# Two routing gates of an audio tower: four buffers in place of two, products two tiles behind the transposes, low parts two tiles behind

## The chip, the cores and the metric

The kernel runs on one core of one Trainium2 chip. The metric is the device time of one execution in microseconds (us), lower is better. The kernel before takes 1582.01 us, the median of three runs (1581.81 to 1584.39).

The core has five engines with a queue each, which run side by side and order themselves by semaphores: TensorE (PE, with the weight loads listed apart as PEld), VectorE (DVE), ScalarE (ACT), GpSimd (POOL) and SyncE (SP, which issues DMAs). An instruction that waits holds up everything behind it in its own queue.

## The reference, cut to what matters

The whole is a small tower over 2048 tokens of 256 features: block statistics make the tokens, then attention, a mixture of experts, a second attention, a second mixture of experts. The change touches the two gates, that is the step ahead of each mixture of experts, in which every token is normalised and scored against 8 experts:

```python
h = h + _L0_ffn_ref(_layernorm(h, axis=-1), ...)     # first mixture
h = h + _L1_attn_ref(_layernorm(h, axis=-1), ...)
h = h + _L1_ffn_ref(_layernorm(h, axis=-1), ...)     # second mixture

# first gate                                          # second gate
scores = sigmoid(xf @ gate_w.T)                       logits = xt @ gate_w
biased = scores + expert_bias                         probs = softmax(logits)
_, sel = top_k(biased, 2)                             topw, topi = top_k(probs, 2)
```

Behind the gate every expert computes on the same normalised tokens, so the gate stage also has to leave them behind turned (features down the partitions), which is what the expert matmuls read. For the second mixture the kernel keeps each number as two bf16 parts, a high part and the rest (the low part), once as rows of tokens and once turned.

## The kernel before, in words

**Stages.** `build` (line 2440) runs the stages one after the other: statistics, projection, attention 0, gate 0 (`stage_gate`, line 949), shared and routed experts 0, attention 1, and `stage_moe1` (line 1996), which begins with gate 1 and goes on to the routing, the shared ("base") expert and the routed experts. Each stage is a block with one program per engine; no engine starts a stage before all have left the one before.

**Tiles.** A gate goes through 16 tiles of 128 tokens (`NT`). `over` (line 133) writes out the first tiles and puts the rest into a hardware loop whose turn handles `per` tiles, here 2; for both gates tiles 0 to 3 are written out and the loop turns 6 times. The object `a` that a step gets has the tile number `a.t`, its place in the turn `a.k` and `a.b = a.k % 2`, which picks one of two buffers. `a.at(-1)` is the tile before.

**Gate 0, by engine, for a tile.** VectorE: `centre` (`normalise`, line 637) writes the normalised tokens `xn`. TensorE: `transposes` (line 1015, the instruction is on line 1019) turns both halves of 128 features into a PSUM bank `ps_x`. ScalarE: `take` (line 1002, instruction on line 1006) copies the bank to `xt` in SBUF. TensorE: `logits` (instruction on line 1025) multiplies `xt` with the gate's 8 columns, 2 matmuls that the engine runs as 4 passes, into its 8 columns of `ps_g`. GpSimd: `keep` (line 995) copies `xt` into the big `xT` that the experts read. TensorE's order is transposes of tile t, then products of tile t-1.

**Gate 1, by engine, for a tile.** VectorE: `centre`, as before. ScalarE: `high` (line 2255) writes the high part of `xn` as bf16 rows. GpSimd: `low` (line 2119) subtracts it from `xn` and writes the low part. TensorE: `tokens` (line 2146) transposes `xn` into `ps_x`, whose two banks are lent by the experts (`ps_u[1][2]`, shown as g_u, and `ps_m`, shown as g_m). ScalarE: `take` copies the bank twice, to `xt` as f32 (line 2260) and to `xT` as bf16, the turned high part (line 2261). VectorE: `low_turned` (line 2323) subtracts that from the bank and writes the turned low part. TensorE: `logits` (line 2152). The order in the queues is written out by hand:

```python
gate(a) on TensorE:  tokens(a);  logits(a.at(-1))
gate(a) on ScalarE:  high(a);    take(a)
gate(a) on VectorE:  centre(a);  low_turned(a.at(-1))
```

**Waits for free buffers** stand in front of the writers as `wait(engine, semaphore, a.t - 1)`: in gate 1 `centre` waits until the tile two back is transposed and its low part written, `tokens` until `low_turned` of the tile two back is through, `take` until its products are.

**Behind gate 1.** When all products are there (semaphore `g_ps` at 16), GpSimd clears a tile and VectorE starts the routing; TensorE waits for the last `low_turned` (semaphore `kept` at 16) and goes on with 12 base units, an up product of 66 matmuls (line 2181) and a down product of 17 (line 2192) each, beside which the routing and the dispatch of token rows run. Then come 39 routed blocks of the same two products, whose weights are loaded block by block, and 4 more base units.

Of the kernel before, what the change touches and what calls it, by code (L numbers as in the profile page):

```python
# [948 lines left out]
def stage_gate(K, name, experts, route, xT, later=()):  # L949
# [8 lines left out]
    with ExitStack() as ctx:  # L958
# [26 lines left out]
        def _(pool):  # L985
# [4 lines left out]
            def keep(a):  # L990
# [3 lines left out]
                src = xt[:, a.b, :].rearrange("p (c m) -> p c m", c=DC)  # L994
                pool.tensor_copy(out=xT[:, :, ds(a.t * P, P)], in_=src).then_inc(S["kept"], 1)
            over(pool, 0, NT, keep)

        @block.scalar
        def _(act):
            root_norm(K, act, norm)  # L1000

            def take(a):
                act.wait_ge(S["xT_ps"], a.t + 1)
                wait(act, S["g_ps"], a.t - 1)
                wait(act, S["kept"], a.t - 1)
                act.activation(xt[:, a.b, :], ps_x[a.b][:, 0:D], ACT.Copy).then_inc(S["xt_ready"], 1)
            over(act, 0, NT, take)
# [4 lines left out]
        def _(pe):  # L1012
            pe.wait_ge(loaded, 16)

            def transposes(a):
                pe.wait_ge(S["xn_ready"], a.t + 1)
                wait(pe, S["xt_ready"], a.t - 1)
                for c in range(DC):
                    last = pe.transpose(ps_x[a.b][:, c * P:(c + 1) * P], xn[:, a.b, c * P:(c + 1) * P], K.ident[:, :])
                last.then_inc(S["xT_ps"], 1)  # L1020

            def logits(a):
                pe.wait_ge(S["xt_ready"], a.t + 1)
                for c in range(DC):
                    last = pe.matmul(ps_g[:, ds(a.t * E, E)], xt[:, a.b, c * P:(c + 1) * P], wg[:, c, :],
# [3 lines left out]
            def step(a):  # L1029
                transposes(a)  # L1030
                logits(a.at(-1))
            transposes(tile(0))
            over(pe, 1, NT, step)
            logits(tile(NT - 1))

        @block.vector
        def _(dve):
# [9 lines left out]
            over(dve, 0, NT, centre)  # L1047
# [948 lines left out]
def stage_moe1(K, xT, plan, slots, weights):  # L1996
# [21 lines left out]
    with ExitStack() as ctx:  # L2018
# [6 lines left out]
        xn, xt = sb("xn", [P, 2, D]), sb("xt", [P, 2, D])  # L2025
# [16 lines left out]
        ps_x = [ps_u[1][2], ps_m]  # L2042
# [66 lines left out]
        def _(pool):  # L2109
# [5 lines left out]
            def low(a):  # L2115
# [3 lines left out]
                pool.tensor_tensor(out=plan.rows[:, ds(a.t, 1), D:2 * D], in0=xn[:, a.b:a.b + 1, :], in1=plan.rows[:, ds(a.t, 1), 0:D],  # L2119
                                   op=ALU.subtract).then_inc(S["lo_ready"], 1)  # L2120
            over(pool, 0, NT, low)
# [19 lines left out]
        def _(pe):  # L2141
            def tokens(a):
                pe.wait_ge(S["xn_ready"], a.t + 1)
                wait(pe, S["kept"], a.t - 1)
                for c in range(DC):
                    last = pe.transpose(ps_x[a.b][:, c * P:(c + 1) * P], xn[:, a.b, c * P:(c + 1) * P], K.ident[:, :])  # L2146
                last.then_inc(S["xT_ps"], 1)

            def logits(a):
                pe.wait_ge(S["xt_ready"], a.t + 1)  # L2150
                for c in range(DC):
                    last = pe.matmul(ps_g[:, ds(a.t * E, E)], xt[:, a.b, c * P:(c + 1) * P], wg[:, c, :],  # L2152
# [372 lines left out]
```

## Time and profile before

| | |
|---|---|
| median of three runs | 1582.01 us |
| the profiled execution: time | 1585.29 us |
| the profiled execution: span from first to last instruction | 1583.4 us |
| TensorE busy | 1328.8 us, 84% of the span |
| weight loads busy | 1085.7 us, 69% |
| VectorE busy | 1149.3 us, 73% |
| ScalarE busy | 722.3 us, 46% |
| GpSimd busy | 607.3 us, 38% |
| mean granted TensorE clock | 0.934 |

The profile is of one execution. Its rows give an instruction or a merged run of equal ones: when it starts, how long it is busy, its engine, the line of the kernel and the operation with what it writes and reads; in square brackets the idle time of its engine just before, and what ended it. "PEclk" is the granted TensorE clock as a share of full speed. A matmul is listed by its moving operand, a weight load (PEld) by the stationary one, and the two overlap. The first group of rows below is the view that sums busy time over a stretch: start and end, its length, then for each engine the busy us with the number of instructions, the granted clock, the busy share of the DMA engines and GB/s.

### The profile page before, as it was taken

Reading aid. Unit: us, or ns where it says so; the run is one execution under the profiler, and the core shown is the slowest. Engines: PE = TensorE matmul, PEld = TensorE weight load, DVE = VectorE, ACT = ScalarE, POOL = GpSimd, SP = SyncE. Lnnn points to the kernel's source line nnn. Section 1 sums busy time; section 2 is a strip of 40 time slices with the busy share of each in tenths; the row PEclk is TensorE's granted clock in tenths of the full one; section 3 lists DMA queues with packets and bytes.
Section 4 is the critical chain, followed back from the end, with each engine's and each line's share of the span. In section 5 each row is a group of like instructions: output and inputs, shape, how many; then the busy total and the mean of one; then the engine's idle time right before and its main releaser. Section 6 shows DMA issues by size and latency. Waiting matters only on the chain. (4 is left out here: it accounts for less than half of the span.)

```text
span 1583.4 us, 32514 instructions
## 1 busy us (share of the span) xinstructions
PE 1328.8 (84%) x11238; PEld 1085.7 (69%) x11238; DVE 1149.3 (73%) x2463; ACT 722.3 (46%) x1355; POOL 607.3 (38%) x384
## 2 busy tenths in 40 slices
PE   2999888968886877675888889888887899999996
PEld 2877777856766454343566666766676798999996
DVE  7999995557884469895787887887864655666566
ACT  3665664624542246554354544535433433434442
POOL 0000000135551049994676666666642360111110
PEclk9999999989996899987899999999987899999999
DMA  5242450000000213437222313122111156999985
GB/s 215 107 160 107 159 170 3 1 0 2 0 0 19 92 46 107 140 97 195 96 95 81 110 63 127 63 83 107 64 64 57 66 226 236 413 420 419 419 359 171
DMA packets 62612, 212.18 MB, mean 134 GB/s; under 512 B 13072, under 2 KB 40560, under 8 KB 47184
## 3 DMA queue, kind: packets, MB, share of 16 engines
q1 hardware_dynamic: 59136, 201.92, 34.2%
q0 software_dynamic: 3408, 9.38, 1.5%
q8 instruction: 40, 0.66, 0.2%
q14 instruction: 28, 0.23, 0.0%
HBM read 174.49 MB, written 36.78 MB: 133 GB/s over the span
## 5 line engine op out<-in xcount | busy, mean ns | idle before, releaser
L1791 PE MATMUL b_ps_f<-wb,b_xb 128*128 128x512 bf16 x576 | 145.8, 402 | 14.2 <-POOL b_xb L1670 12.0
L450 PE MATMUL ps_mean<-x,diag 128*128 128x256 f32 x512 | 117.9, 390 | 46.5 <-ACT diag L409 46.5
L2181 PE MATMUL g_u<-g_xg,w_b 128*128 128x128 bf16 x2574 | 151.0, 220 | 1.4 <-issue 0.8
L2181 PEld LDWEIGHTS g_u<-g_xg,w_b 128*128 128x128 bf16 x2574 | 145.3, 98 | 9.4 <-issue 8.0
L450 PEld LDWEIGHTS ps_mean<-x,diag 128*128 128x128 f32 x512 | 98.6, 195 | 65.1 <-ACT diag L409 46.1
L2284 ACT ACTIVATE g_silu<-g_u 128x256 f32<-128x256 f32 x165 | 62.9, 384 | 167.0 <-PE g_u L2181 165.0
L1389 POOL TENSOR_TENSOR h<-h,e_rnd 128x512 f32<-128x512 f32 x64 | 133.0, 2114 | 8.6 <-ACT e_rnd L1445 8.6
L1722 ACT ACTIVATE b_fT<-b_ps_t 128x512 f32<-128x512 f32 x128 | 70.0, 592 | 126.6 <-PE b_ps_t L1802 126.0
L1664 POOL TENSOR_TENSOR b_feat<-b_feat,b_frec 128x2048 f32<-128x2048 f32 x32 | 124.7, 3899 | 0.0
L2136 POOL DMA_INDIRECT expert_outputs<-g_y,g_dest x39 | 37.5, 962 | 219.6 <-DVE g_dest L2364 209.7
L2192 PE MATMUL g_d<-w_b,g_hb 128*128 128x256 bf16 x935 | 113.4, 276 | 9.4 <-DVE h L2380 7.8
L1658 POOL TENSOR_TENSOR b_fold<-b_feat 128x1024 f32<-128x1024 f32 x32 | 75.2, 2349 | 118.9 <-ACT b_feat L1708 118.8
L458 PE MATMUL ps_var<-x,diag 128*128 128x256 f32 x512 | 113.2, 379 | 1.7 <-ACT x L414 1.7
L1791 PEld LDWEIGHTS b_ps_f<-wb,b_xb 128*128 128x128 bf16 x576 | 59.1, 103 | 77.8 <-issue 14.4
L458 PEld LDWEIGHTS ps_var<-x,diag 128*128 128x128 f32 x512 | 97.2, 190 | 15.3 <-ACT x L414 2.1
L500 POOL TENSOR_TENSOR shift<-shift,pos 128x256 f32<-128x256 f32 x1 | 0.7, 723 | 275.3 <-SPq L476 275.3
L2192 PEld LDWEIGHTS g_d<-w_b,g_hb 128*128 128x128 bf16 x935 | 90.2, 99 | 20.5 <-issue 7.1
L1708 ACT ACTIVATE b_feat<-b_feat 128x2048 f32<-128x2048 f32 x32 | 61.2, 1911 | 81.3 <-DVE b_feat L1911 81.3
L1687 POOL TENSOR_TENSOR b_halves<-b_whole,b_halves 128x1224 bf16<-128x1224 f32 x32 | 81.9, 2559 | 40.1 <-DVE b_feat L1925 40.1
L357 DVE CUSTOM_DVE_ANT_0 prod<-x,wproj 128x256 f32<-128x256 f32 x256 | 89.7, 419 | 10.2 <-DMA x<-in_x 10.1
L1820 PEld LDWEIGHTS b_ps_o<-b_v,b_sc 128*128 128x128 f32 x512 | 66.3, 199 | 32.9 <-issue 22.7
L1802 PE MATMUL b_ps_t<-ident,b_feat 128*128 128x128 f32 x512 | 73.2, 290 | 18.5 <-DVE b_feat L1925 18.3
(266 smaller groups left out, 3115.6 us busy)
## 6 DMA issues: line engine op xcount, KB each, us to landing
w_b<-expert_words SPq DMA_DIRECT2D x40, 2176.0 KB, 7.6
x<-in_x SPq DMA_DIRECT2D x16, 2048.0 KB
b_whole<-in_f_words SPq DMA_DIRECT2D x16, 1224.0 KB, 7.5
expert_words<-b_halves SPq DMA_DIRECT2D x32, 612.0 KB, 4.0
e_grow<-gates SPq DMA_DIRECT2D x8, 1024.0 KB, 4.7
g_xr<-slots SPq DMA_DIRECT2D x39, 130.0 KB, 9.7
slots<-zero SPq DMA_DIRECT2D x1, 4992.0 KB, 25.1
w_b<-expert_outputs SPq DMA_DIRECT2D x8, 512.0 KB, 7.2
```

The lines of the kernel that those rows point to most:

```text
L357: last = dve.tensor_tensor_reduce(out=prod[:, k, :], in0=x[:, a.k, k * D:(k + 1) * D], in1=wproj[:, :], scale=1.0, scalar=0.0, op0=ALU.mul ...
L450: last = pe.matmul(ps_mean[a.b][:, 0:D], diag[:, a.k, k * P:(k + 1) * P], x[:, a.k, k * D:(k + 1) * D], start=(k == 0), stop=(k == BLK - 1))
L458: last = pe.matmul(ps_var[a.b][:, 0:D], diag[:, a.k, k * P:(k + 1) * P], x[:, a.k, k * D:(k + 1) * D], start=(k == 0), stop=(k == BLK - 1))
L1389: pool.tensor_tensor(out=hs, in0=hs, in1=rnd[:, (n.k * NO + j) % 4, :], op=ALU.add).then_inc(S["added"], 1)
L1658: pool.tensor_tensor(out=fold[:, j, :, :], in0=f[:, :, 0:half], in1=f[:, :, half:F1], op=ALU.add).then_inc(S["folded"], 1)
L1664: pool.tensor_tensor(out=f, in0=f, in1=frec[:, s, :].rearrange("p (h a) -> p h a", a=1).broadcast_to([P, 2 * H1, F1]), op=ALU.mult).then_i ...
L1687: pool.tensor_tensor(out=halves[:, a.b, 1, cols], in0=whole[:, a.b, cols], in1=halves[:, a.b, 0, cols], op=ALU.subtract).then_inc(low_read ...
L1722: act.activation(fT[:, g % 2, j, :, :], ps_t[b][:, :].rearrange("p (h m) -> p h m", h=HG), ACT.Copy).then_inc(S["t_read"], 1)
L1791: last = pe.matmul(out[:, cols], xb[:, a.b, xh, c * P:(c + 1) * P], wb[:, wh, j, c, cols], start=(i == 0), stop=(i == len(parts) - 1))
L1802: last = pe.transpose(ps_t[b][:, i * P:(i + 1) * P], feat[:, a.b * 2 + j, g * HG + i, :, :].rearrange("p s f -> p (s f)"), K.ident[:, :])
L2181: last = pe.matmul(ps_u[n.b][i][:, j * SB:(j + 1) * SB], w(c0, P), x(xh, kc), start=(m == 0), stop=(m == len(parts) - 1))
L2192: last = pe.matmul(ps_d[:, 0:D], hb[:, n.b, hh, c, :], w(c0, D), start=(m == 0), stop=(m == len(parts) - 1))
```

## The change

Both gates get four buffers each for `xn`, `xt` and the PSUM banks `ps_x` (gate 1 borrows two more of the experts' banks), picked by `a.k` in a loop whose turn handles 4 tiles; the waits for a free buffer look four tiles back in place of two. TensorE's products of a tile come behind the transposes of the tile two later (before: one later). In gate 1 VectorE's `low_turned` also comes behind the `centre` of the tile two later (before: one later). Tiles 0 to 3 are still written out; the loops turn 3 times.

```diff
# stage_gate (gate 0)
-        xn = sb("xn", [P, 2, D])
-        xt = sb("xt", [P, 2, D])
+        xn = sb("xn", [P, 4, D])
+        xt = sb("xt", [P, 4, D])
-        ps_x = [ctx.enter_context(nc.psum_tensor(f"{name}ps_x{b}", [P, 512], F32)) for b in range(2)]
+        ps_x = [ctx.enter_context(nc.psum_tensor(f"{name}ps_x{b}", [P, 512], F32)) for b in range(4)]
...
-            over(pool, 0, NT, keep)
+            over(pool, 0, NT, keep, per=4)
...
-                wait(act, S["g_ps"], a.t - 1)
-                wait(act, S["kept"], a.t - 1)
-                act.activation(xt[:, a.b, :], ps_x[a.b][:, 0:D], ACT.Copy).then_inc(S["xt_ready"], 1)
-            over(act, 0, NT, take)
+                wait(act, S["g_ps"], a.t - 3)
+                wait(act, S["kept"], a.t - 3)
+                act.activation(xt[:, a.k, :], ps_x[a.k][:, 0:D], ACT.Copy).then_inc(S["xt_ready"], 1)
+            over(act, 0, NT, take, per=4)
...
             def step(a):
                 transposes(a)
-                logits(a.at(-1))
-            transposes(tile(0))
-            over(pe, 1, NT, step)
-            logits(tile(NT - 1))
+                logits(a.at(-2))
+            transposes(tile(0, 4))
+            transposes(tile(1, 4))
+            over(pe, 2, NT, step, per=4)
+            logits(tile(NT - 2, 4))
+            logits(tile(NT - 1, 4))
...
             def centre(a):
-                wait(dve, S["xT_ps"], a.t - 1)
-                normalise(K, dve, a, xn[:, a.b, :]).then_inc(S["xn_ready"], 1)
+                wait(dve, S["xT_ps"], a.t - 3)
+                normalise(K, dve, a, xn[:, a.k, :]).then_inc(S["xn_ready"], 1)
# stage_moe1 (gate 1)
-        xn, xt = sb("xn", [P, 2, D]), sb("xt", [P, 2, D])
+        xn, xt = sb("xn", [P, 4, D]), sb("xt", [P, 4, D])
-        ps_x = [ps_u[1][2], ps_m]
+        ps_x = [ps_u[1][2], ps_m, ps_u[1][0], ps_u[1][1]]
...
             def tokens(a):
                 pe.wait_ge(S["xn_ready"], a.t + 1)
-                wait(pe, S["kept"], a.t - 1)
+                wait(pe, S["kept"], a.t - 3)
...
             def gate(a):
                 tokens(a)
-                logits(a.at(-1))
+                logits(a.at(-2))
...
-            tokens(tile(0))
-            over(pe, 1, NT, gate)
-            logits(tile(NT - 1))
+            tokens(tile(0, 4))
+            tokens(tile(1, 4))
+            over(pe, 2, NT, gate, per=4)
+            logits(tile(NT - 2, 4))
+            logits(tile(NT - 1, 4))
...
             def take(a):
                 act.wait_ge(S["xT_ps"], a.t + 1)
-                wait(act, S["g_ps"], a.t - 1)
+                wait(act, S["g_ps"], a.t - 3)
...
-            over(act, 0, NT, gate)
+            over(act, 0, NT, gate, per=4)
...
             def centre(a):
-                wait(dve, S["xT_ps"], a.t - 1)
-                wait(dve, S["lo_ready"], a.t - 1)
+                wait(dve, S["xT_ps"], a.t - 3)
+                wait(dve, S["lo_ready"], a.t - 3)
...
             def gate(a):
                 centre(a)
-                low_turned(a.at(-1))
+                low_turned(a.at(-2))
...
-            centre(tile(0))
-            over(dve, 1, NT, gate)
-            low_turned(tile(NT - 1))
+            centre(tile(0, 4))
+            centre(tile(1, 4))
+            over(dve, 2, NT, gate, per=4)
+            low_turned(tile(NT - 2, 4))
+            low_turned(tile(NT - 1, 4))
```

## Rows read from the trace of the kernel before

**Rows 1.** Busy by stretch (gates 0, 1): length, PE, PEld, DVE, ACT, POOL, PEclk, DMA.

```profile
496.20:515.60 19.40, 19.34 (x96) 18.90 (x96) 5.97 (x15) 7.18 (x17) 6.51 (x16) 0.50 0.06 20
1211.70:1235.30 23.60, 20.20 (x96) 19.14 (x97) 12.82 (x31) 16.83 (x49) 10.74 (x16) 0.50 0.19 80
```

**Rows 2.** Timeline, gate 0: weight loads at the start and end.

```profile
496.18 0.71 PEld L1019 LDWEIGHTS f_ps_x<-ident,f_xn 128*128 128x128 f32 x4 [6.55 <-DMA f_bias<-in_f_gate_bias]
...
498.00 0.48 PEld L1019 LDWEIGHTS f_ps_x<-ident,f_xn 128*128 128x128 f32 x2
...
513.26 0.48 PEld L1019 LDWEIGHTS f_ps_x<-ident,f_xn 128*128 128x128 f32 x2
...
513.72 1.83 PEld L1025 LDWEIGHTS f_ps_g<-f_wg,f_xt 128*128 128x128 f32 x8
```

**Rows 3.** Timeline, gate 1: two tiles in the steady loop.

```profile
1222.53 0.43 DVE L637 TENSOR_SCALAR g_xn<-h,mv,rstd 128x256 f32 x1 [0.29 <-issue]
...
1223.09 0.29 PEld L2146 LDWEIGHTS g_u<-ident,g_xn 128*128 128x128 f32 x2 [0.58 <-issue]
...
1223.35 0.41 DVE L637 TENSOR_SCALAR g_xn<-h,mv,rstd 128x256 f32 x1
...
1223.90 0.38 ACT L2260 ACTIVATE g_xt<-g_u 128x256 f32<-128x256 f32 x1 [0.32 <-PE g_u L2146]
...
1224.08 0.48 PEld L2146 LDWEIGHTS g_m<-ident,g_xn 128*128 128x128 f32 x2
1224.18 0.38 ACT L2261 ACTIVATE xT<-g_u 128x256 f32 x1
...
1224.82 0.42 DVE L2323 TENSOR_TENSOR xT<-g_u,xT 128x256 f32 x1 [1.06 <-ACT xT L2261]
...
1225.14 0.67 POOL L2119 TENSOR_TENSOR plan_words<-g_xn,plan_words 128x256 f32 x1 [0.54 <-ACT plan_words L2255]
...
1225.53 0.44 DVE L637 TENSOR_SCALAR g_xn<-h,mv,rstd 128x256 f32 x1 [0.28 <-issue]
```

**Rows 4.** Timeline, gate 1: its first tiles.

```profile
1211.17 0.74 DVE L637 TENSOR_SCALAR g_xn<-h,mv,rstd 128x256 f32<-128x256 f32 x2
1211.70 0.21 PEld L2146 LDWEIGHTS g_u<-ident,g_xn 128*128 128x128 f32 x2 [5.53 <-issue]
...
1212.69 0.93 PEld L2152 LDWEIGHTS g_d<-wg,g_xt 128*128 128x128 f32 x4 [0.45 <-ACT g_xt L2260]
...
1213.06 0.43 DVE L2323 TENSOR_TENSOR xT<-g_u,xT 128x256 bf16<-128x256 f32 x1 [1.16 <-ACT xT L2261]
...
1213.40 0.67 POOL L2119 TENSOR_TENSOR plan_words<-g_xn,plan_words 128x256 bf16<-128x256 f32 x1 [0.43 <-ACT plan_words L2255]
1213.40 0.82 DVE L637 TENSOR_SCALAR g_xn<-h,mv,rstd 128x256 f32<-128x256 f32 x1
...
1214.27 0.29 PEld L2146 LDWEIGHTS g_u<-ident,g_xn 128*128 128x128 f32 x2 [0.65 <-DVE g_xn L637]
```

**Rows 5.** Timeline, gate 1: its last weight loads, the unit behind.

```profile
1233.08 0.48 PEld L2146 LDWEIGHTS g_m<-ident,g_xn 128*128 128x128 f32 x2
...
1233.54 1.83 PEld L2152 LDWEIGHTS g_d<-wg,g_xt 128*128 128x128 f32 x8
...
1235.28 5.56 PEld L2181 LDWEIGHTS g_u<-xT,w_b 128*128 128x128 bf16 x66
```

**Rows 6.** Timeline, after gate 1: TensorE around the first stall.

```profile
1256.90 3.39 PE L2192 MATMUL g_d<-w_b,g_hb 128*128 128x256 bf16 x17 [2.89 <-DVE h L2380]
...
1260.13 3.85 PE L2181 MATMUL g_u<-xT,w_b 128*128 x66
...
1263.81 2.02 PE L2192 MATMUL g_d<-w_b,g_hb 128*128 128x256 bf16 x17
```

**Rows 7.** Timeline, after gate 1: TensorE behind the second stall.

```profile
1313.50 3.03 PE L2192 MATMUL g_d<-w_b,g_hb 128*128 128x256 bf16 x17 [3.12 <-DVE h L2380]
...
1316.33 4.53 PE L2181 MATMUL g_u<-g_xg,w_b 128*128 128x128 bf16 x66
```

More of the change, by code:

```diff
@@ L1016, in transposes @@
                 pe.wait_ge(S["xn_ready"], a.t + 1)
-                wait(pe, S["xt_ready"], a.t - 1)
+                wait(pe, S["xt_ready"], a.t - 3)
                 for c in range(DC):
-                    last = pe.transpose(ps_x[a.b][:, c * P:(c + 1) * P], xn[:, a.b, c * P:(c + 1) * P], K.ident[:, :])
+                    last = pe.transpose(ps_x[a.k][:, c * P:(c + 1) * P], xn[:, a.k, c * P:(c + 1) * P], K.ident[:, :])
                 last.then_inc(S["xT_ps"], 1)
@@ L1024, in logits @@
                 for c in range(DC):
-                    last = pe.matmul(ps_g[:, ds(a.t * E, E)], xt[:, a.b, c * P:(c + 1) * P], wg[:, c, :],
+                    last = pe.matmul(ps_g[:, ds(a.t * E, E)], xt[:, a.k, c * P:(c + 1) * P], wg[:, c, :],
                                      start=(c == 0), stop=(c == DC - 1))
@@ L1043, in centre @@
             def centre(a):
-                wait(dve, S["xT_ps"], a.t - 1)
-                normalise(K, dve, a, xn[:, a.b, :]).then_inc(S["xn_ready"], 1)
-            over(dve, 0, NT, centre)
+                wait(dve, S["xT_ps"], a.t - 3)
+                normalise(K, dve, a, xn[:, a.k, :]).then_inc(S["xn_ready"], 1)
+            over(dve, 0, NT, centre, per=4)
             dve.wait_ge(S["g_ps"], NT)
@@ L2118, in low @@
                 K.hold(pool)
-                pool.tensor_tensor(out=plan.rows[:, ds(a.t, 1), D:2 * D], in0=xn[:, a.b:a.b + 1, :], in1=plan.rows[:, ds(a.t, 1), 0:D],
+                pool.tensor_tensor(out=plan.rows[:, ds(a.t, 1), D:2 * D], in0=xn[:, a.k:a.k + 1, :], in1=plan.rows[:, ds(a.t, 1), 0:D],
                                    op=ALU.subtract).then_inc(S["lo_ready"], 1)
-            over(pool, 0, NT, low)
+            over(pool, 0, NT, low, per=4)
             pool.wait_ge(S["g_ps"], NT)
@@ L2143, in tokens @@
                 pe.wait_ge(S["xn_ready"], a.t + 1)
-                wait(pe, S["kept"], a.t - 1)
+                wait(pe, S["kept"], a.t - 3)
                 for c in range(DC):
-                    last = pe.transpose(ps_x[a.b][:, c * P:(c + 1) * P], xn[:, a.b, c * P:(c + 1) * P], K.ident[:, :])
+                    last = pe.transpose(ps_x[a.k][:, c * P:(c + 1) * P], xn[:, a.k, c * P:(c + 1) * P], K.ident[:, :])
                 last.then_inc(S["xT_ps"], 1)
@@ L2151, in logits @@
                 for c in range(DC):
-                    last = pe.matmul(ps_g[:, ds(a.t * E, E)], xt[:, a.b, c * P:(c + 1) * P], wg[:, c, :],
+                    last = pe.matmul(ps_g[:, ds(a.t * E, E)], xt[:, a.k, c * P:(c + 1) * P], wg[:, c, :],
                                      start=(c == 0), stop=(c == DC - 1))
@@ L2254, in high @@
                 K.hold(act)
[L2255 removed]
+                act.activation(plan.rows[:, ds(a.t, 1), 0:D], xn[:, a.k:a.k + 1, :], ACT.Copy).then_inc(S["hi_ready"], 1)
             def take(a):
                 act.wait_ge(S["xT_ps"], a.t + 1)
[L2259 to L2261 removed]
+                wait(act, S["g_ps"], a.t - 3)
+                act.activation(xt[:, a.k, :], ps_x[a.k][:, 0:D], ACT.Copy).then_inc(S["xt_ready"], 1)
+                act.activation(xT[:, 0, :, ds(a.t * P, P)], ps_x[a.k][:, 0:D].rearrange("p (c m) -> p c m", c=DC),
                                ACT.Copy).then_inc(S["hiT_ready"], 1)
```

9 lines of the change are left out of this document (3 added, 6 removed).

## Prediction

> **What bounds the kernel now.** The table of busy time came first: two stretches, the first gate (gate 0) and the second (gate 1), both running 16 tiles through the same 96 matrix instructions on TensorE [rows 1]. Gate 0 takes 19.40 us and TensorE is busy 19.34 of them, with its weight loads at 18.90. Gate 1 takes 23.60 us for the same TensorE work, and TensorE is busy 20.20: 3.40 us of holes. So gate 0 is bound by TensorE already and gate 1 by something else. In both the granted clock is 0.50, the lower level of 1.2 GHz.
>
> Then the timeline of gate 0 for the price of a tile when TensorE never waits [rows 2]: the transposes of tile 2 start at 498.00 and those of tile 15 at 513.26, 13 tiles in 15.26 us, **1.174 us a tile**. From transposes (T) to the products (L) behind them are 513.72 - 513.26 = 0.46, so from L to the next T 0.71.
>
> Then the timeline of gate 1, two tiles of the steady loop [rows 3]. What comes back at the same place is `centre` of an even tile: 1222.53 and 1225.53, 3.00 us for two tiles, 1.50 each. The ring that makes the 3.00: centre(t) 1222.53 -> T(t) 1223.09 (0.56) -> ScalarE's first copy 1223.90 (0.81) -> its second copy 1224.18 (0.28) -> VectorE's `low_turned`(t) 1224.82 (0.64) -> the next even centre 1225.53 (0.71, of which 0.28 are the turn of the loop). No buffer closes it: VectorE's own order does, since low_turned(t) stands ahead of centre(t+2) in its queue. The odd tile's T at 1224.08 costs TensorE nothing, it follows at 0.99; the even one waits, and its weight load shows 0.58 us of idle.
>
> **The change, part by part.** No instruction is added or taken away on any engine: 32 transposes, 64 product halves, 16 centres, 16 or 32 copies stay. No DMA moves and SyncE's queue is the same. What changes is how far apart they stand, and the loops turn 3 times over 4 tiles instead of 6 times over 2.
>
> *Gate 0.* TensorE has 0.06 us of holes to give [rows 1]. The order changes at both ends: T(2) goes ahead of L(0), and L(13) falls behind T(15). Worked through: T(0) 496.18, T(1) and T(2) 0.46 each behind (the T to L distance, taken for T to T, which no steady row shows), L(0) about 497.55, T(3) 498.26, T(15) 12 x 1.174 later at 512.35, L(13) 0.46 behind. Products without transposes between them are 0.87 apart (half of 1233.54 to 1235.28 [rows 5]), so the stage's TensorE ends at 512.81 + 3 x 0.87 = 515.42. Today: 513.26 + 0.46 + 2 x 0.87 = 515.46. I take **0**. Bounds: 0.3 either way, if T to T costs 0.15 more or less than 0.46 and the ends shift likewise.
>
> *Gate 1, the steady part.* low_turned moves from one centre behind to two, so centre(t+3) is the first that stands behind low_turned(t). The ring keeps its price and covers three tiles: 3.00 / 3 = 1.00 a tile; with TensorE saturated, the load pair of T takes 0.48 instead of 0.29 (the odd and the even one), so about 0.2 more in the ring, 1.07. Both are under 1.174: TensorE becomes the bound, as in gate 0. ScalarE is busy 16.83 us with 49 instructions [rows 1], 1.05 a tile, and its copies overlap (1223.90 and 1224.18 start 0.28 apart at 0.38 each), so it fits. GpSimd has 10.74, 0.67 a tile. The four buffers must be there for the moved order (the wait for three tiles back is then always old), but by themselves they remove no wait that shows.
>
> *Gate 1, its start* [rows 4]. T(0) at 1211.70, T(1) behind it. The two centres take 0.74, so the third, now in front of low_turned(0), ends near 1212.3 and T(2) fills the 0.45 us in which TensorE waits for ScalarE before L(0) at 1212.69. L(0) slips to about 1212.85. But low_turned(0) stays at 1213.06, and centre(3) then takes the place of today's centre(2): 1213.40, with 0.82 us instead of 0.41, to 1214.22. So T(3) starts where T(2) starts now, at **1214.27**. TensorE stands still about 0.7 us there. Bounds: if centre(3) isn't held T(3) comes at 1213.6, 0.7 better; nothing in the rows makes it later.
>
> *Gate 1, its end* [rows 5]. T(15) at 1214.27 + 12 x 1.174 = 1228.36, then 0.46 and three products at 0.87: the first base unit's weight load at **1231.43**. Now it is at 1235.28. Gain **3.85 us**. Upper bound 4.6, with the start not held. Lower bound: nothing, if the ring isn't shortened.
>
> *Behind the gate.* The last product releases VectorE's routing, whose result releases the dispatch, and the base units run beside it. All of that starts with the gate's end and not at a fixed time, so it moves as a whole. What may not keep step is the clock: after two stalls TensorE runs slow for a while. The down products cost 3.39 us behind the first stall against 2.02 at full rate [rows 6], and 3.03, with 4.53 for the next up products against 3.85, behind the second [rows 7]: 1.4 and 1.7 us lost today. Where the clock comes back may fall differently, so I keep 1.0 us either way around the sum.
>
> **The sum.** 0 + 3.85 = 3.85 us. The profiled execution has a span of 1583.4 and a time of 1585.29; it would come to 1581.4. The median of three is 1582.01, 3.3 below the profiled one, so 1582.01 - 3.85 = **1578.2 us**, 0.24% faster.
>
> Two rules of the Trainium skill bear on it. The row first: GpSimd's subtraction runs 1213.40 to 1214.07 and the centre that starts with it takes 0.82 and ends 0.15 after it [rows 4]; the one at 1225.53 takes 0.44 and ends 0.16 behind the subtraction of 1225.14 [rows 3]. The Trainium skill, SBUF — State Buffer, section "SBUF: two separate sides", says that VectorE (in a mode that uses both ports) and GpSimd share a port pair as an exclusive lock, and that the later one is blocked until the other is through. By that rule, with which these rows agree, the closer packing could make every centre a blocked one; rival 1 prices it from these rows. Second row: gate 0 shows TensorE busy in 19.34 of 19.40 us at clock 0.50 to the end [rows 1]. The Trainium skill, TensorE: Matmul & The Clock Gate, Part 1, says that sustained activity releases the throttle; by that rule gate 1, once dense, would run at full rate. Rival 3 is that case; gate 0 speaks against it.
>
> **Rivals.**
> 1. *VectorE becomes the bound of gate 1, held by GpSimd.* Put together at TensorE's pace: GpSimd's subtraction starts 1.06 behind T of its tile (1224.08 to 1225.14) and low_turned 1.73 behind (1223.09 to 1224.82). With tiles 1.174 apart, centre(t+2) starts beside the subtraction of tile t and is through 0.15 behind it: 1.06 + 0.67 + 0.15 = 1.88 behind T(t), 0.47 ahead of T(t+2), which needs 0.13 between (1222.96 to 1223.09). It fits by 0.34 us. For: the held centre of 0.82, with low_turned 0.42 and the turn's 0.28 over four tiles: 1.31 a tile if nothing overlaps. Against: VectorE's starts do overlap (0.34 from the low_turned of 1213.06 to the centre of 1213.40, with 0.43 busy [rows 4]), and the 0.34 us of slack. At 1.31, 12 tiles cost 1.6 more: gain 2.2, **1579.8**.
> 2. *The clock gives it back: slower.* Place: the two stalls behind gate 1. If TensorE comes back to full rate one unit later at both, the first costs 1.7 more on the up products (5.56 at mostly low rate [rows 5] against 3.85) and 1.4 on the next down, the second 1.0 and 1.4: 5.5 in all, **1583.7**. It decides from 3.85 us of further loss. For: both stalls do sit on the path and end near a change of rate. Against: the same work precedes them at the same distances, so only the phase of the clock is new.
> 3. *TensorE at full rate in gate 1.* The bound is then the ring at about 1.0 a tile: 12 x 0.17 = 2.1 us more, **1576.1**.
> 4. *It doesn't do what it says.* If what holds the even centre is not the order but something else in the loop, the period stays 3.00 and the time **1582.0**. Against: each link of the ring shows its releaser (low_turned waits for ScalarE, 1.06 us [rows 3]).
>
> **How the numbers follow.** Forecast 0.66, rival 1 0.15, rival 2 0.04, rival 3 0.05, rival 4 0.10. A measurement of this kernel can tell about 0.2%, 3.2 us, from no change, so faster means below 1578.85. The forecast's 3.85 is only 0.7 above that mark, and the clock's 1.0 and the bounds of the start cut into it: I give it three of four for faster, 0.50, with rival 3 0.55, and a little of rival 1 0.57. Slower: rival 2 and a share of the clock's phase in rival 4, 0.05. Within: 0.38. Range: the forecast's own is 1576.6 to 1579.6; to hold 8 of 10 it goes up over rival 1 with the clock's 1.0 against it, 1580.9, and down to rival 3, 1575.6.
>
> **What would show it.** In the table by stretches: gate 0 at 19.4 us still, gate 1 at about 19.8, TensorE's holes in it under 1 us, all at the start. In the timeline: T of neighbouring tiles 1.17 apart in gate 1; one long centre near 1213.4; three products in a row at the end, then the base unit near 1231.4 after as many us before it as now. Distances of 1.25 or more with long centres speak for rival 1, durations of halves for rival 3, an unchanged 3.00 for rival 4. If gate 1 is shorter by 3.85 and the whole is not, the stalls behind it have grown: rival 2. The prediction is wrong if gate 0 gains or loses over 0.5 us.

## The result and the profile after

The changed kernel takes 1571.67 us, the median of four runs (1567.89 to 1574.58), against 1581.91 us (1581.38 to 1584.39, four runs) before: ratio 0.9931, 95% interval 0.9907 to 0.9954. The gain is 10.2 us where 3.85 were forecast; the time lies below the range. Its profiled execution has a time of 1574.58 us and a span of 1572.7 us.

First the stretches of both gates in the changed kernel, in the view of [rows 1]: start and end, length, busy us with instructions of PE, PEld, DVE, ACT and POOL, granted clock, DMA share, GB/s. The line below them is a part of attention 1, which lies between the gates and was not touched.

```profile
500.30:519.60 19.30, 19.13 (x96) 19.04 (x96) 5.90 (x16) 7.43 (x17) 6.44 (x16) 0.50 0.06 22
1205.00:1224.30 19.30, 19.01 (x95) 18.83 (x96) 14.74 (x31) 16.54 (x49) 10.72 (x16) 0.50 0.23 96
...
896.00:1113.00 217.00, 190.20 (x1264) 146.98 (x1264) 170.31 (x265) 101.83 (x128) 148.53 (x56) 1.00 0.25 92
```

The same part of attention 1 before the change:

```profile
893.00:1119.00 226.00, 196.83 (x1267) 150.31 (x1266) 184.69 (x266) 102.28 (x128) 144.61 (x56) 0.97 0.24 89
```

Gate 1 is 19.30 us long in place of 23.60, with TensorE busy in 19.01 of it: it is now bound by TensorE as gate 0 is. But nearly the same work of attention 1 (1264 against 1267 matmuls on TensorE) also takes 217 us in place of 226, with VectorE busy 170 in place of 185. Most of the rest came from there, in code that the diff doesn't touch.

The stages of the profiled executions, in us. The kernels below the first three rows are the experiments further down. Attention 0 runs from its first `centre` to that of gate 0; attention 1 from the start of GpSimd's last addition of the experts before it to the first `centre` of gate 1, with the preparation of its weights. "Behind" is from there to the end and holds gate 1. Gate 0 with its routing, 25.8 to 26.2 everywhere, and what comes ahead of attention 0 are left out:

| kernel | attention 0 | shared and routed experts 0 | attention 1 | behind | span |
|---|---|---|---|---|---|
| before | 149.4 | 187.0 | 502.3 | 372.2 | 1583.4 |
| changed | 153.8 | 186.8 | 492.0 | 368.2 | 1572.7 |
| changed, profiled again | 150.6 | 186.9 | 492.1 | 368.5 | 1571.1 |
| gate 0 only | 150.5 | 186.7 | 492.0 | 374.3 | 1576.3 |
| gate 1 only | 149.5 | 186.8 | 501.4 | 367.4 | 1577.0 |
| one memset on VectorE | 150.4 | 186.7 | 491.8 | 371.8 | 1574.6 |
| one memset on GpSimd | 149.5 | 186.9 | 499.3 | 371.1 | 1579.1 |
| before, order fixed | 149.4 | 187.1 | 492.9 | 371.0 | 1572.8 |

Read the column of attention 1: there are two groups, 499 to 502 and 492 to 493.

**What happens there.** Attention 1 goes through its tiles in 16 passes and handles the features of a tile in two halves. GpSimd multiplies a half (line 1664 before, 1666 after), and VectorE then clamps it from below (1925, 1927), while GpSimd is at the next half; both work on SBUF tiles of 128x2048. Before the change, one pass, from TensorE's last products of a tile on:

```profile
878.55 3.62 PE L1838 MATMUL b_ps_o<-b_wo,b_yT 128*128 128x256 f32 x16
...
882.43 3.63 POOL L1664 TENSOR_TENSOR b_feat<-b_feat,b_frec 128x2048 f32<-128x2048 f32 x1
882.68 0.43 DVE L1952 TENSOR_TENSOR h<-b_ps_o,h 128x256 f32 x1 [2.07 <-PE b_ps_o L1838]
...
886.64 3.63 POOL L1664 TENSOR_TENSOR b_feat<-b_feat,b_frec 128x2048 f32<-128x2048 f32 x1
886.90 4.46 DVE L1925 TENSOR_SCALAR b_feat<-b_feat 128x2048 f32<-128x2048 f32 x1
```

And after it:

```profile
882.36 3.62 PE L1840 MATMUL b_ps_o<-b_wo,b_yT 128*128 128x256 f32 x16
886.14 0.42 DVE L1954 TENSOR_TENSOR h<-b_ps_o,h 128x256 f32 x1 [1.72 <-PE b_ps_o L1840]
886.26 3.62 POOL L1666 TENSOR_TENSOR b_feat<-b_feat,b_frec 128x2048 f32<-128x2048 f32 x1
...
890.36 1.23 DVE L1927 TENSOR_SCALAR b_feat<-b_feat 128x2048 f32<-128x2048 f32 x1
890.47 4.60 POOL L1666 TENSOR_TENSOR b_feat<-b_feat,b_frec 128x2048 f32<-128x2048 f32 x1
```

Four starts behind the end of TensorE's products (882.17 and 885.98) tell it. GpSimd's first multiplication comes 0.26 and 0.28 behind, its second 4.21 later in both. VectorE's add into `h` comes **0.51** behind before and **0.16** after, its clamp 4.22 later in both. So the late add puts the clamp 0.26 behind the second multiplication, and it takes 4.46 us, to 1.09 behind that one's end; the early add puts it 0.11 ahead, it takes 1.23, and GpSimd is the one that takes 4.60. When VectorE is second its operation takes 3.23 us more; when GpSimd is second its own takes 0.98 more. VectorE is also the busier engine there. The Trainium skill, SBUF — State Buffer, section "SBUF: two separate sides", says that GpSimd and a VectorE operation in a mode that uses both ports take a shared port pair as an exclusive lock, and that whoever comes second is blocked until the first is through: this trace agrees in both directions.

Taken over the loop, before and after (busy us and mean ns, then the idle time before it):

```profile
L1925 DVE TENSOR_SCALAR b_feat<-b_feat 128x2048 f32<-128x2048 f32 x32 | 63.8, 1993 | 19.9 <-POOL b_feat L1664 19.9
```

```profile
L1927 DVE TENSOR_SCALAR b_feat<-b_feat 128x2048 f32<-128x2048 f32 x32 | 46.8, 1461 | 28.8 <-POOL b_feat L1666 28.8
```

Before, five adds, one in every second pass, are late (0.51 us the first, 0.28 the others), and each is followed by a clamp of 4.5 to 4.7 us that the changed kernel doesn't have. Those five passes, from the products of one tile to those of the next, are 28.8 to 28.9 us long and one of them 29.9, where the same passes of the changed kernel are 26.9 to 27.1: 10.0 us together, and 10.2 over the first 14 passes. VectorE's 17 us less are not all on the path.

Is it the clock instead? Two of the five passes before the change, and one of the same place after it:

```profile
934.59:964.50 29.91, 26.54 (x160) 19.72 (x159) 24.46 (x34) 12.84 (x17) 17.59 (x7) 0.89 0.22 84
1047.60:1076.38 28.78, 23.99 (x160) 18.29 (x159) 24.49 (x34) 12.62 (x17) 17.58 (x7) 1.00 0.23 87
```

```profile
1044.99:1072.08 27.09, 23.75 (x161) 18.39 (x160) 21.14 (x34) 12.65 (x17) 18.57 (x7) 1.00 0.25 93
```

The second has a granted clock of 1.00 all along and is 1.7 us too long all the same, so the long clamp does that without the clock. The first has 0.89 and is another 1.1 longer. The granted clock falls in four of the five long passes, each time behind the long clamp, and may add to the loss.

### The profile page after: what moved, and what is told of

It is laid out like the page before. It is cut to its first block and busy times, and to the rows that moved or that the text cites. A ratio compares the mean times of both kernels' runs of the same rounds, so it can differ in the third digit from the quotient of the medians.

```text
span 1572.7 us, 32462 instructions
## 1 busy us (share of the span) xinstructions
PE 1324.3 (84%) x11238; PEld 1085.2 (69%) x11238; DVE 1134.2 (72%) x2463; ACT 720.8 (46%) x1355; POOL 611.1 (39%) x384
## 5 line engine op out<-in xcount | busy, mean ns | idle before, releaser
L1793 PE MATMUL b_ps_f<-wb,b_xb 128*128 128x512 bf16 x576 | 141.2, 393 | 14.3 <-POOL b_xb L1672 12.0
L1666 POOL TENSOR_TENSOR b_feat<-b_feat,b_frec 128x2048 f32<-128x2048 f32 x32 | 129.7, 4055 | 0.0
L1813 PE MATMUL b_ps_s<-b_fT 128*128 128x128 f32 x512 | 73.9, 288 | 21.0 <-ACT b_fT L1724 21.0
L1473 DVE TENSOR_TENSOR e_hid<-e_pos 128x512 bf16<-128x512 bf16 (+1 forms) x96 | 79.2, 873 | 14.0 <-ACT e_pos L1440 14.0
## 6 DMA issues: line engine op xcount, KB each, us to landing
slots<-zero SPq DMA_DIRECT2D x1, 4992.0 KB, 27.4
```

Of the source, the lines that this page charges most:

```text
L1473: dve.tensor_tensor(out=hid[0:w, n.b, c, :], in0=pos[0:w, slot, :], in1=pos[0:w, slot, :], op=ALU.mult).then_inc(S["hid_ready"], 1)
L1666: pool.tensor_tensor(out=f, in0=f, in1=frec[:, s, :].rearrange("p (h a) -> p h a", a=1).broadcast_to([P, 2 * H1, F1]), op=ALU.mult).then_i ...
L1793: last = pe.matmul(out[:, cols], xb[:, a.b, xh, c * P:(c + 1) * P], wb[:, wh, j, c, cols], start=(i == 0), stop=(i == len(parts) - 1))
L1813: last = pe.matmul(ps_s[:, i * P:(i + 1) * P], fT[:, g % 2, 1, i, :], fT[:, g % 2, 0, i, :], start=True, stop=True)
```

## The experiments

Two things were to be told apart: what each part of the change brings in its own gate, and why attention 1 gets shorter. For the second the rivals were the phase of TensorE's clock, or the time at which attention 1 is entered (theory A below), gate 0's buffers or the place of its code (C), and the order of VectorE and GpSimd at the port, set by where VectorE's instructions lie (D). Theory B has the gain come with gate 1, or by chance. Every kernel was timed beside runs of the kernel before on the same chip; these came to 1583.94, 1584.57, 1584.3 and 1584.83 us on the four chips, so ratios are what to compare.

**Each gate alone, and both again.** `gate0_only` has the diff's part in `stage_gate` alone, `gate1_only` the part in `stage_moe1` alone, `after_again` is the changed kernel once more.

> Only gate 0 is changed, gate 1 is as before. The changed kernel was 10.2 us faster by the medians, while gate 1 itself became 4.3 us shorter and attention 1, whose code is untouched, 10.3 us shorter (495.0 to 484.7); attention 0 in front of gate 0 was 4.2 longer. Theory A (the phase of TensorE's clock): the small shift that gate 0's new order makes decides whether every second pass of attention 1 falls to the low rate, so this kernel alone should show passes of 27.1 us without the 28.8 and come out 5 to 7 us faster than before, near 1575 to 1577, with gate 0 itself 19.4 to 19.8 us. Theory B (the gain in attention 1 comes with gate 1's part, or by chance in a run): no difference, 1581 to 1583, passes of 27.2 and 28.8 in turn. The prediction's own working says 0 for gate 0: 1582.

> Only gate 1 is changed, gate 0 is as before. Gate 1 runs behind attention 1, so it can't change the clock there. Theory A (gate 0 sets the phase of attention 1): attention 1 stays at about 495 us with passes of 28.8 in between, gate 1 takes 19.3 instead of 23.6 and the time is 4.3 us less than before, 1577.5 to 1578. Theory B (attention 1's gain comes without gate 0's change): nearly the whole gain, 1571 to 1573.

> The changed kernel again, unaltered, beside the others on the same chip. Theory A expects attention 1 at about 484.7 us again with passes of 27.1, since its phase is set by the stages in front; attention 0, 4.2 us longer in the profile than before, may be back at 145.7 us, since nothing in front of it was changed. A rival by chance expects attention 1 anywhere from 484 to 496.

Measured: gate 0 only 1576.10 us, ratio 0.9953 (0.9936 to 0.9970); gate 1 only 1581.22, 0.9984 (0.9975 to 0.9992); both 1572.5, 0.9926 (0.9912 to 0.9941). The part that was priced at nothing brings 7.8 us and the one priced at 3.85 brings 2.7. The sum, 10.5, is near the 11.4 of both. In the traces gate 1 is 19.51 us long where it is changed and 23.65 where it is not, and attention 1 is short (492.0 and 492.1) where gate 0 is changed and long (501.4) where it is not. So the extra gain hangs on gate 0's edit, and not on gate 1's, which comes after attention 1 anyway. Gate 0 only came out at the 1575 to 1577 that theory A forecast, but A was the wrong reason, as the memset below shows. Gate 1 only missed its 1577.5 to 1578: its interval, 1.3 to 4.0 us of gain, does not hold the 4.1 that its gate is shorter by in the trace. The pair with the order fixed, below, gives 4.2 for both gates; what took the rest here is open.

**Low parts one tile behind.** On the changed kernel, in gate 1:

```diff
-                low_turned(a.at(-2))
+                low_turned(a.at(-1))
-            centre(tile(1, 4))
-            over(dve, 2, NT, gate, per=4)
-            low_turned(tile(NT - 2, 4))
+            over(dve, 1, NT, gate, per=4)
```

> The changed kernel with VectorE's low parts in gate 1 one tile behind again; four buffers, loops over four tiles and products two tiles behind stay. By the prediction's ring (low_turned of tile t stands ahead of centre of tile t+2) the period of gate 1 goes back to about 1.4 to 1.5 us a tile and the stage from 19.3 to 22.5 to 23.6 us; the kernel is 3 to 4 us slower than the changed one, 1575 to 1576. The rival (the buffers or the products' distance shortened the stage) keeps 1.17 a tile, 19.3 us and 1571.7.

Measured: 1576.5 us, ratio 0.9959 (0.9944 to 0.9973), 4.0 us behind the changed kernel on the same chip; gate 1 is 24.38 us long, 0.8 over the expected range and over the old gate's 23.58. Its steady loop, where the order is the old one:

```profile
1212.09 0.42 DVE L2327 TENSOR_TENSOR xT<-g_u,xT 128x256 f32 x1 [0.99 <-ACT xT L2265]
1212.52 0.71 DVE L637 TENSOR_SCALAR g_xn<-h,mv,rstd 128x256 f32 x1
...
1213.36 0.29 PEld L2148 LDWEIGHTS g_u<-ident,g_xn 128*128 128x128 f32 x2 [0.57 <-issue]
```

VectorE waits 0.99 us for ScalarE ahead of `low_turned` and TensorE has its hole of 0.57 again [rows 3]. Four buffers and products two tiles behind are all still there, so they alone don't shorten gate 1: the order of `low_turned` does, as the ring said.

**Products one tile behind**, in gate 1 of the changed kernel:

```diff
-                logits(a.at(-2))
+                logits(a.at(-1))
-            tokens(tile(1, 4))
-            over(pe, 2, NT, gate, per=4)
-            logits(tile(NT - 2, 4))
+            over(pe, 1, NT, gate, per=4)
```

> The changed kernel with the products of gate 1 one tile behind the transposes again; four buffers, loops over four tiles and low parts two tiles behind stay, gate 0 stays changed. By the ring that the prediction named, VectorE's order alone set gate 1's period, so this keeps 1.17 us a tile and a stage of 19.3 to 19.6 us, and the time is that of the changed kernel within 0.5 us, 1571.5 to 1572.5. If the distance of the products counts, gate 1 is over 20.5 us and the time over 1573.

Measured: 1569.96 us (1567.70 to 1574.27), ratio 0.9911 (0.9883 to 0.9939), its interval overlapping that of the changed kernel. Gate 1 is 19.18 us, with the transposes 1.17 apart from tile 3 on but for one 1.29:

```profile
1206.44 0.48 PEld L2148 LDWEIGHTS g_u<-ident,g_xn 128*128 128x128 f32 x2
1207.61 0.48 PEld L2148 LDWEIGHTS g_u<-ident,g_xn 128*128 128x128 f32 x2
1208.79 0.48 PEld L2148 LDWEIGHTS g_m<-ident,g_xn 128*128 128x128 f32 x2
```

The greater distance of the products brings nothing in gate 1.

**Gate 0 with buffers alone.** `gate0_only` with products one tile behind the transposes as before, so that TensorE's order in the gate is the old one (the loops turn over four tiles, four buffers stay).

> The kernel before, with gate 0's four buffers, waits and loops over four tiles, but its products still one tile behind the transposes; gate 1 as before. Measured so far: gate 0 changed alone makes gate 0 0.30 us shorter (19.69 instead of 19.99 from the first centre to the last product) and attention 1, behind it and untouched, 10 us shorter (492.1 to 502.4 from the end of experts 0 to gate 1), with the granted clock no longer falling in its passes from 894 us on. Theory A (phase): the 0.30 us of the stage's length do it. Here the order of TensorE is as before, so gate 0 keeps 19.95 to 20.0 and attention 1 its 501 to 503, time 1582 to 1584. Theory C (it is the buffers, or where the longer loops put the code behind them): attention 1 at 492, time about 1576.

**Gate 0 later by a set time.** Copies on VectorE at the end of the untouched `stage_gate`, 1, 4 and 8 of them:

```diff
             route(dve, chain, logit, bias, rev, work, one, S)
+            for _ in range(4):
+                chain.done(dve.tensor_copy(out=work["place"][:, :, :], in_=work["eq"][:, :, :]))
```

> The kernel before, with one extra copy of 128x128 words on VectorE in gate 0's routing, about 0.32 us on the path to the next stage. Theory A (phase of the clock against the stages): attention 1 may move to another of its lengths (487 to 503), by luck of the phase, and the total then moves by that and not by 0.3. Theory C (code or buffers): attention 1 stays at 501 to 503 and the time is that of the kernel before plus 0.3 us.

> As before it, with four extra copies, about 1.3 us of pure delay. Theory A: at least one of the three delays ends with attention 1 near 487 to 493 us and is, for all its added work, faster than the kernel before by 5 us or more. Theory C: 1.3 us slower than before, attention 1 at 501 to 503.

> As before it, with eight extra copies, about 2.6 us of pure delay. Theory A: attention 1 at another of its lengths in at least one of the three. Theory C: 2.6 us slower than before, attention 1 at 501 to 503.

Measured: buffers alone 1573.64 us, ratio 0.9929 (0.9912 to 0.9945); the delays 1572.29, 1573.78 and 1575.78, ratios 0.9926 (0.9909 to 0.9942), 0.9931 (0.9915 to 0.9948) and 0.9943 (0.9926 to 0.9959). The three delays do nothing but **more** work than the kernel before, and are 9 to 12 us faster than it. TensorE's order in gate 0 was left alone in all four, so the gain doesn't need it. Theory A had no gain for `gate0_buffers`, and theory C none for the delays, which have no new buffers: both fail. A stage moved by a little, by more and by still more gives the gain each time, which speaks against a single phase of the time or of the clock. In all four the clamps that took 4.5 to 4.7 us in every second pass of the loop's middle take 1.23.

**An instruction without an effect.** One memset of a tile that nobody reads, once at the head of VectorE's part of `stage_gate`, while VectorE waits there for a DMA, so that it adds no time (the idle time ahead of the first `centre` is 1.64 us before and 1.41 behind the memset), and once in GpSimd's part:

```diff
+        pad = sb("pad", [P, 16])
...
             prepare_norm(K, dve, norm)
+            dve.memset(pad[:, :], 0.0)
             dve.wait_ge(loaded, 16 * (1 + (name + "gate_bias" in ins)))
# pool_pad: not that line, but this one in GpSimd's part
+            pool.memset(pad[:, :], 0.0)
```

> The kernel before with one tiny extra instruction (a 128x16 memset of a tile nobody reads) in VectorE's queue at the head of gate 0, where VectorE waits 1.6 us for the bias anyway: no time is added anywhere. So far: in the kernel before, and in it with gate 1 alone changed, the add that takes the output of attention 1 starts 0.27 to 0.51 us behind TensorE in every second pass of the loop, in all kernels whose VectorE queue is longer or shorter in front of it 0.15; and the clamp of the features (VectorE, 128x2048) then starts 0.2 us behind GpSimd's multiplication instead of 0.1 ahead of it, and takes 4.45 to 4.7 us instead of 1.23. Theory D (it is where the instructions of VectorE's loop come to lie): the shift of one instruction is enough, attention 1 is 487 or 492 us, the add starts 0.15 behind, and the time is 1572 to 1576. Theory A (phase of TensorE's clock, stage lengths): nothing in time is changed, so attention 1 stays at 501 to 503 and the time at 1582 to 1585.

> The same extra memset, of the same tile, but in GpSimd's queue at the head of gate 0, beside its other memsets and ahead of any wait that matters. Theory D in the narrow form (VectorE's code alone): attention 1 stays at 501 to 503 us with adds 0.28 late in every second pass, time 1582 to 1585. If it is any engine's code, or chance, it goes to 487 or 492.

Measured: on VectorE 1575.44 us, ratio 0.9938 (0.9919 to 0.9957); on GpSimd 1582.15, ratio 0.9989 (0.9979 to 1.0). The pass of each that answers to those above, VectorE's first:

```profile
884.62 0.42 DVE L1954 TENSOR_TENSOR h<-b_ps_o,h 128x256 f32 x1 [1.71 <-PE b_ps_o L1840]
...
888.84 1.24 DVE L1927 TENSOR_SCALAR b_feat<-b_feat 128x2048 f32<-128x2048 f32 x1
888.93 4.62 POOL L1666 TENSOR_TENSOR b_feat<-b_feat,b_frec 128x2048 f32<-128x2048 f32 x1
```

```profile
881.19 0.42 DVE L1954 TENSOR_TENSOR h<-b_ps_o,h 128x256 f32 x1 [2.07 <-PE b_ps_o L1840]
...
885.16 3.61 POOL L1666 TENSOR_TENSOR b_feat<-b_feat,b_frec 128x2048 f32<-128x2048 f32 x1
885.41 4.45 DVE L1927 TENSOR_SCALAR b_feat<-b_feat 128x2048 f32<-128x2048 f32 x1
```

The idle time ahead of the add is 1.71 us in the one and 2.07 in the other, and the clamp takes 1.24 or 4.45. Both kernels have the new tile, so it is not where things lie in SBUF. GpSimd's memset is not without any effect: it leaves the five late adds and their clamps, but an early clamp of 3.54 us takes 1.68, and attention 1 is 499.3 us instead of 502.3. What decides on the late adds is something more ahead of attention 1 in VectorE's own queue. All seventeen profiles agree: in thirteen, the two of the changed kernel among them, the VectorE queue differs there from that of the kernel before, and the adds come at most 0.16 behind; in four it doesn't (before, gate 1 only, the memset on GpSimd, before with the order fixed below), and these have the five late ones. Why the queue counts is not shown.

**The order at the port, fixed.** In attention 1, on the kernel before and on the changed one, GpSimd's second multiplication waits for VectorE's first clamp:

```diff
                 if has(a, 1):
                     low(a.at(1))
+                pool.wait_ge(S["feat_ready"], a.t * 2 + 1)
                 scale(a, 1)
```

> The kernel before with one wait more in attention 1: GpSimd's second multiplication of a pass waits until VectorE's clamp of the first half is through. By theory D the loss in attention 1 is GpSimd's 3.6 us multiplication taking the way to SBUF 0.1 to 0.2 us ahead of VectorE's 1.2 us clamp; with the order fixed no clamp takes over 1.7 us, attention 1 comes to 483 to 488 us also with the gates of before, and the time to 1568 to 1572, 12 to 16 us less than before. If the lost time is the clock's or the late add's own, attention 1 stays above 495 and the time above 1578.

> The changed kernel with the same wait in attention 1. With attention 1 out of the comparison, the two gates alone stand between this and the kernel before with the wait: 0.30 in gate 0 and 4.3 in gate 1 by the traces, 3.9 by the prediction. So 4 to 5 us under that one, about 1564 to 1568, and faster than the changed kernel by 4 to 8.

Measured: on the kernel before 1576.19 us, ratio 0.9950 (0.9933 to 0.9967); on the changed one 1572.0, ratio 0.9920 (0.9904 to 0.9935). The first, in its pass, and all 32 clamps (min, median, max in ns):

```profile
884.01 0.43 DVE L1953 TENSOR_TENSOR h<-b_ps_o,h 128x256 f32 x1 [1.99 <-PE b_ps_o L1839]
...
888.23 1.22 DVE L1926 TENSOR_SCALAR b_feat<-b_feat 128x2048 f32<-128x2048 f32 x1
889.52 3.62 POOL L1664 TENSOR_TENSOR b_feat<-b_feat,b_frec 128x2048 f32<-128x2048 f32 x1 [1.43 <-ACT b_halves L1760]
...
L1926 DVE TENSOR_SCALAR b_feat<-b_feat x32: 1216/1227/1674, 751.8 to 1165.9; 128x2048 f32<-128x2048 f32 x32
```

The add is as late as before (0.51 us here, 0.28 in the later ones), but no clamp takes longer than 1.67 us and 8.1 us are gone. So nearly all that the late add costs, it costs through the port, and this kernel shows both halves apart: attention 1 is 492.9 us here and 492.2 in the changed kernel with the wait. With the order fixed in both, what is left between them is mainly the gates' own part: 1576.19 - 1572.0 = 4.2 us, against 0.30 (gate 0) and 4.28 (gate 1) by the traces.

Both times are above what was expected, 1568 to 1572 and 1564 to 1568, and on the changed kernel the wait brings nothing that can be told (1572.0 us, where that kernel without it took 1571.67 and 1572.5 beside other runs of the kernel before). The wait has a price of its own. From the fifth pass to the eleventh a pass is 27.3 to 27.4 us with it in both kernels, where the changed kernel's is 27.1 without it. But it takes away the two long clamps that the changed kernel still has, of 3.55 and 4.46 us. The two about cancel.

**Two memsets, and sixteen,** at the same place, to see whether the number matters:

> The kernel before with two tiny memsets (128x1) instead of one in VectorE's queue in the wait at the head of gate 0. If the late add of attention 1 comes from one position of the loop's code only, a shift by two takes it away as the shift by one did: adds 0.15 behind, attention 1 487 or 492 us, 1570 to 1577. If it comes and goes with every other place it is back: 499 to 503 us and 1582 to 1585.

> As before it, with sixteen tiny memsets (128x1), still within the wait for the bias. If the position counts by blocks of 16 instructions or fewer that divide 16, the late add is back, attention 1 at 499 to 503 us and the time at 1582 to 1585; if the blocks are larger or it is another thing than position, the add is 0.15 behind, attention 1 487 or 492 us, 1570 to 1577.

Measured: 1574.44 us, ratio 0.9936 (0.9916 to 0.9956), and 1575.29, ratio 0.9940 (0.9921 to 0.9961), as with one. Attention 1 takes 491.7 and 492.3. The slow place of the queue was not met again, so which places are slow stays open.

## Why the prediction was wrong

**What bounds gate 1, and the ring: right.** The transposes stand 1.17 us apart from tile 5 on, TensorE's own pace of [rows 2], where two tiles took 3.00 [rows 3]; `low_one_behind` shows that the order of `low_turned` is the ring, `products_one_behind` that the greater distance of the products isn't needed. The four buffers were there in both, so they are not enough, and whether fewer would do was not tried.

**Gate 1's size: a little small.** From the first transposes to the base unit it was 23.58 us [rows 4, 5] and is 19.30: 4.28 for the 3.85. The start and the end:

```profile
1205.04 0.25 PEld L2148 LDWEIGHTS g_u<-ident,g_xn 128*128 128x128 f32 x2 [5.52 <-issue]
...
1206.53 0.42 DVE L2327 TENSOR_TENSOR xT<-g_u,xT 128x256 bf16<-128x256 f32 x1 [0.96 <-ACT xT L2265]
1206.87 0.41 DVE L637 TENSOR_SCALAR g_xn<-h,mv,rstd 128x256 f32<-128x256 f32 x1
1207.17 2.08 POOL L2121 TENSOR_TENSOR plan_words<-g_xn,plan_words 128x256 bf16<-128x256 f32 x3 [0.85 <-ACT plan_words L2259]
1207.33 0.29 PEld L2148 LDWEIGHTS g_u<-ident,g_xn 128*128 128x128 f32 x2 [0.23 <-DVE g_xn L637]
...
1208.74 0.29 PEld L2148 LDWEIGHTS g_u<-ident,g_xn 128*128 128x128 f32 x2 [0.17 <-issue]
...
1213.62 0.65 DVE L637 TENSOR_SCALAR g_xn<-h,mv,rstd 128x256 f32 x1
1214.39 0.67 POOL L2121 TENSOR_TENSOR plan_words<-g_xn,plan_words 128x256 f32 x1 [0.28 <-ACT plan_words L2259]
1214.42 0.48 PEld L2148 LDWEIGHTS g_m<-ident,g_xn 128*128 128x128 f32 x2
...
1219.04 0.84 DVE L637 TENSOR_SCALAR g_xn<-h,mv,rstd 128x256 f32 x1
1219.06 0.67 POOL L2121 TENSOR_TENSOR plan_words<-g_xn,plan_words 128x256 f32 x1 [0.47 <-ACT plan_words L2259]
...
1221.46 0.48 PEld L2148 LDWEIGHTS g_u<-ident,g_xn 128*128 128x128 f32 x2
1221.92 2.68 PEld L2154 LDWEIGHTS g_d<-wg,g_xt 128*128 128x128 f32 x12
...
1224.34 1.70 PEld L2183 LDWEIGHTS g_u<-xT,w_b 128*128 128x128 bf16 x15
```

The term that was off in the start is centre(3): it was priced at 0.82, held by GpSimd's subtraction, and took 0.41, since the subtraction of 1207.17 started 0.3 us behind it. In gate 1 only it took 0.81. T(3) stands 2.29 behind T(0) where 2.57 were worked out; 0.04 of that goes again by T(15), at 16.42 for 16.66. The other term is the end: from T(15) to the base unit (1224.34) 2.88 us where 0.46 + 3 x 0.87 = 3.07 were put.

**Rival 1** (VectorE held by GpSimd) did not come about, but its mechanism is there: nine of the twelve centres from tile 4 on took 0.64 to 0.84 us, the other three 0.41 to 0.48. One of them holds TensorE up: centre(4) takes 0.68 us and ends at 1208.62, and TensorE stands still for 0.17 us until T(4) at 1208.74. The others end in time. The one of 1213.62 ends at 1214.27, and TensorE takes its tile at 1214.42, on its pace: 0.02 us to spare over the 0.13 that it needs, where 0.34 had been worked out.

**Rival 3** (TensorE at full rate in gate 1) fell: the granted clock is 0.50, the level of 1.2 GHz, in a stretch in which TensorE is busy for 19.01 of 19.30 us. The Trainium skill, TensorE: Matmul & The Clock Gate, Part 1, says that sustained activity releases the throttle; in this stage it did not, as in gate 0.

**Rival 2** (the clock gives it back behind the gate) fell: from the base unit's weight load to the end it is 348.1 us before and 348.4 after. The down products behind the two stalls take 3.67 and 2.75 us, against 3.39 and 3.03, and the up products behind the second 4.81 against 4.53 [rows 6, 7]:

```profile
1246.12 3.67 PE L2194 MATMUL g_d<-w_b,g_hb 128*128 128x256 bf16 x17 [2.89 <-DVE h L2384]
...
1303.01 2.75 PE L2194 MATMUL g_d<-w_b,g_hb 128*128 128x256 bf16 x17 [3.12 <-DVE h L2384]
1305.55 4.81 PE L2183 MATMUL g_u<-g_xg,w_b 128*128 128x128 bf16 x66
```

**Rival 4** fell with the period.

**Gate 0: nothing expected, 0.30 us found.** From the first centre to the last product it is 19.69 us in place of 19.99, and 19.99 in `gate0_buffers`, so the 0.30 is that of the new order of products. It is the bound that the text had named, for the reason that it gave: the first three transposes stand 0.27 and 0.43 apart and not 0.46, so T(15) comes 15.92 behind T(0) for the 16.17 worked out. By its own test (wrong if gate 0 gains over 0.5) this step stands.

**The step that failed is the sum.** "0 + 3.85" holds the two gates and nothing else: nearly 700 us of other stages between them were taken to keep their length, since no instruction of theirs was touched. The text looked at what starts behind gate 1 and never at attention 1, which stands between the gates and was 10 us shorter. A pair of engines there ran with 0.1 to 0.3 us between winning and losing a lock, and the edit in gate 0 tipped it, as a mere memset in VectorE's queue does. That gate 0's edit works through that queue too is the likely reading; the edit without its part on VectorE was not run. The term for gate 0 was 0: in the gate itself it is 0.3 us, for the whole kernel the edit there brought 7.8. The profile of before had the sign of it in the row of line 1925: a mean of 1993 ns where an undisturbed one takes 1.22 us, in a loop whose work is the same every pass.

**The account of the whole.** By the traces gate 1 gives 4.3, gate 0 0.3 and attention 1 10.2 us over its passes, 14.8 in all; the medians gained 10.2 and 11.4. What gives some back lies in attention 0, ahead of every edit: it took 149.4 us in the profile before and 153.8 in that of the changed kernel, which leaves 10.4 of the 14.8, and the spans differ by 10.7. In the second profile of the changed kernel it took 150.6. In the changed kernel's first profile the last 40 us of it have a granted clock of 0.77, in that of before the last 36 have 0.89:

```profile
460.00:500.00 40.00, 25.52 (x350) 18.36 (x350) 24.04 (x56) 12.56 (x27) 8.35 (x12) 0.77 0.04 6
```

```profile
460.00:496.00 36.00, 21.24 (x352) 15.68 (x350) 24.62 (x58) 12.57 (x27) 8.35 (x12) 0.89 0.05 9
```

Attention 0 takes 149.4 to 149.5 us in the four kernels with late adds and 150.4 to 153.9 in twelve of the thirteen others, but 149.5 in `delay1`, whose adds are early. So a longer attention 0 is not what makes the adds early; why it is longer was not tried. Also open are why a place in VectorE's queue makes its add late, and a second split of attention 1: in `low_one_behind`, `gate0_buffers`, `delay1` and `delay4` it takes 487 us instead of 492, with a clamp of an early pass at 1.7 us that takes 3.5 in the changed kernel. That clamp can't be all of it, as in the changed kernel with the wait it takes 1.68 and attention 1 still 492.2. The times of these four are not below that of the changed kernel.

## What to carry to other kernels

Before pricing an edit by the stages it touches, look in the untouched ones for a group whose mean time is far over its shortest one: there two engines may race for something, and an edit elsewhere can tip it, by more than it brings itself. Time an edit of this size against a control that only adds an instruction without an effect ahead in the same queue; here that alone gave 8.9 us, where the change gave 10.2. And where such a race is found, try a semaphore for the less busy engine to wait on: on the kernel that lost the race it gave 8.1 us, on the one that already won it nothing, since the wait cost 0.2 to 0.3 us a pass. What it buys is that other edits no longer decide the race, and two kernels can then be compared by their own parts.

## What was not expected of the hardware

- A single VectorE memset of 128x16, over 200 us ahead of a loop and in time that was idle anyway, moves one instruction of that loop from 0.51 and 0.28 us behind its releaser to 0.16, in every second pass, and shortens the kernel by 0.62%. The same memset in GpSimd's queue leaves that instruction late (0.11%, interval up to 0).
- Who comes first by 0.11 or 0.26 us decides between 1.23 and 4.46 us for VectorE's operation over 128x2048, and between 3.62 and 4.60 for GpSimd's.
